# Router gate weights computed one step earlier on GpSimd, two small layer-norm operations moved to VectorE

### What is the reference?

```python
x = x + _L0_attn_ref(_layernorm(x), ...)
x = x + _L0_ffn_ref(_layernorm(x), ...)

def _layernorm(x, axis=-1, eps=1e-05):
    m = jnp.mean(x, axis=axis, keepdims=True)
    v = jnp.var(x, axis=axis, keepdims=True)
    return (x - m) / jnp.sqrt(v + eps)

# _L0_ffn_ref
gates = xf @ router_w + router_b
topv, topi = jax.lax.top_k(gates, TOP_K)          # TOP_K = 2
probs = jax.nn.softmax(topv, axis=-1)
comb = jnp.einsum('nke,nk->ne', jax.nn.one_hot(topi, E, dtype=xf.dtype), probs)
h = gelu(jnp.einsum('nd,edh->enh', xf, w1) + b1[:, None, :])
y = jnp.einsum('enh,ehd->end', h, w2) + b2[:, None, :]
moe_out = jnp.einsum('ne,end->nd', comb, y)
```

### Which lines change?

The variance plus epsilon and the negated mean of the second layer norm, each a 128x4 operation, move from GpSimd (`deviations_after`) to VectorE (the end of `prepare_residual`), as the form with a scalar operand; the tile `eps` goes. `gate_exponentials` and `gate_weights` become one function that runs for batch b+1 after `low_rows` of expert 8 of batch b. So six operations that stood behind `low_rows` of expert 0 of batch b+1 now stand ahead of `low_rows` of expert 9 of batch b. Two waits, on `final_ready` and `comb_tr`, keep the buffers of `comb` and `comb_split` safe.

```diff
@@ deviations_after
                 pool.wait_ge(x1_var, START + b + 1)
-                nc.gpsimd.tensor_tensor(var_eps[:, 0:TPB], mv[:, 0:TPB, 1], eps[:], ALU.add).then_inc(pool_link, 1)
-                nc.gpsimd.tensor_tensor(neg_mean[:], mv[:, 0:TPB, 0], minus_one[:], ALU.mult).then_inc(pool_link, 1)
-                pool.wait_ge(pool_link, START + b * POOL_LINKS + 2)
                 nc.gpsimd.tensor_tensor(rstd[:, 0:TPB], var_eps[:, 0:TPB], half_pow[:, 0:TPB], ALU.pow).then_inc(pool_link, 1)
-                pool.wait_ge(pool_link, START + b * POOL_LINKS + 3)
+                pool.wait_ge(pool_link, START + b * POOL_LINKS + 1)
                 nc.gpsimd.tensor_tensor(shift[:], neg_mean[:], rstd[:, 0:TPB], ALU.mult).then_inc(x1_rstd, 1)
...
-            def gate_exponentials(b):
+            def gate_weights(b, slot, first):
 
                 pool.wait_ge(gap_ready, START + b * 2 + 2)
                 nc.gpsimd.tensor_tensor(e_pair[:, :, 1], e_const[:], gap[:], ALU.pow).then_inc(pool_link, 1)
+                pool.wait_ge(pool_link, START + b * POOL_LINKS + 2)
+                nc.gpsimd.tensor_tensor(e_sum[:], e_pair[:, :, 0], e_pair[:, :, 1], ALU.add).then_inc(pool_link, 1)
+                pool.wait_ge(pool_link, START + b * POOL_LINKS + 3)
+                nc.gpsimd.tensor_tensor(e_sum[:], e_sum[:], minus_one[:], ALU.pow).then_inc(pool_link, 1)
                 pool.wait_ge(pool_link, START + b * POOL_LINKS + 4)
+                nc.gpsimd.tensor_tensor(prob2[:], e_pair[:], e_sum[:].unsqueeze(2).broadcast_to([P, TPB, 2]), ALU.mult).then_inc(pool_link, 1)
                 pool.wait_ge(pool_link, START + b * POOL_LINKS + 5)
+                nc.gpsimd.tensor_tensor(pick[:], pick[:], prob2[:].unsqueeze(3).broadcast_to([P, TPB, 2, NE]), ALU.mult).then_inc(pool_link, 1)
                 pool.wait_ge(pool_link, START + b * POOL_LINKS + 6)
+                nc.gpsimd.tensor_tensor(chosen[:, :, NS:], pick[:, :, 0, :], pick[:, :, 1, :], ALU.add).then_inc(pool_link, 1)
                 pool.wait_ge(pool_link, START + b * POOL_LINKS + 7)
-                pool.wait_ge(comb_tr, START + b)
+                if not first:
+
+                    pool.wait_ge(final_ready, START + b - 1)
+                    pool.wait_ge(comb_tr, START + b)
                 nc.gpsimd.tensor_tensor(comb[:, slot, :, :], chosen[:], per_scale[:].unsqueeze(2).broadcast_to([P, TPB, EXPERTS]), ALU.mult)
                 nc.gpsimd.tensor_copy(comb_split[:, :, 0:3:2, 0:EXPERTS], chosen[:].unsqueeze(2).broadcast_to([P, TPB, 2, EXPERTS])).then_inc(pool_link, 1)
-                pool.wait_ge(pool_link, START + b * POOL_LINKS + 10)
+                pool.wait_ge(pool_link, START + b * POOL_LINKS + 8)
                 nc.gpsimd.tensor_tensor(comb_split[:, :, 1, 0:EXPERTS], chosen[:], comb_split[:, :, 0, 0:EXPERTS],
                                         ALU.subtract).then_inc(comb_ready, 1)
@@ batch (GpSimd)
                     low_rows(b, slot, e)
-                    if e == 0:
-                        gate_weights(b, slot)
                     if ahead and e == 5:
                         deviations_after(b + 1)
                     if ahead and e == 8:
-                        gate_exponentials(b + 1)
+                        gate_weights(b + 1, 1 - slot, False)
 
             deviations_after(0)
-            gate_exponentials(0)
+            gate_weights(0, 0, True)
@@ prepare_residual (VectorE)
                 for t in range(TPB):
                     last = nc.vector.bn_aggr(mv[:, t, :], stats[:, t, :])
-                last.then_inc(x1_var, 1)
+                link(last)
+                link.wait()
+                nc.vector.tensor_scalar(neg_mean[:], mv[:, 0:TPB, 0], -1.0, None, ALU.mult)
+                nc.vector.tensor_scalar(var_eps[:, 0:TPB], mv[:, 0:TPB, 1], LN_EPS, None, ALU.add).then_inc(x1_var, 1)
```

More of the change, by code:

```diff
@@ L198, in attention_ffn @@
         minus_one, per_scale = sb("minus_one", [P, TPB]), sb("per_scale", [P, TPB])
-        eps = sb("eps", [P, TPB])
         prob2 = sb("prob2", [P, TPB, 2])
@@ L254, in attention_ffn @@
         SETUP_DVE = 9
-        SETUP_POOL = 11
-        POOL_LINKS = 10
+        SETUP_POOL = 10
+        POOL_LINKS = 8
         STAT_OPS = 4
@@ L444, in _ @@
             nc.gpsimd.memset(e_pair[:], 1.0).then_inc(setup_pool, 1)
-            nc.gpsimd.memset(eps[:], LN_EPS).then_inc(setup_pool, 1)
             nc.gpsimd.memset(minus_one[:], -1.0).then_inc(setup_pool, 1)
@@ L564, in gate_exponentials @@
                 pool.wait_ge(pool_link, START + b * POOL_LINKS + 4)
-                nc.gpsimd.tensor_tensor(e_sum[:], e_pair[:, :, 0], e_pair[:, :, 1], ALU.add).then_inc(pool_link, 1)
+                nc.gpsimd.tensor_tensor(prob2[:], e_pair[:], e_sum[:].unsqueeze(2).broadcast_to([P, TPB, 2]), ALU.mult).then_inc(pool_link, 1)
                 pool.wait_ge(pool_link, START + b * POOL_LINKS + 5)
-                nc.gpsimd.tensor_tensor(e_sum[:], e_sum[:], minus_one[:], ALU.pow).then_inc(pool_link, 1)
@@ L569, in gate_weights @@
-            def gate_weights(b, slot):
+                nc.gpsimd.tensor_tensor(pick[:], pick[:], prob2[:].unsqueeze(3).broadcast_to([P, TPB, 2, NE]), ALU.mult).then_inc(pool_link, 1)
                 pool.wait_ge(pool_link, START + b * POOL_LINKS + 6)
-                nc.gpsimd.tensor_tensor(prob2[:], e_pair[:], e_sum[:].unsqueeze(2).broadcast_to([P, TPB, 2]), ALU.mult).then_inc(pool_link, 1)
+                nc.gpsimd.tensor_tensor(chosen[:, :, NS:], pick[:, :, 0, :], pick[:, :, 1, :], ALU.add).then_inc(pool_link, 1)
@@ L989, in pair_steps @@
                         score_round(pair, parity, s, j, first, ahead)
-            FFN_LINKS = 8
+            FFN_LINKS = 9
             def prepare_attention(b, link):
```

### What did one profiled run look like?

How to read it: one execution, slowest core, us unless ns; L and a number is a source line. 1 busy time by engine, 2 the same in 40 slices (tenths; PEclk the granted TensorE clock), 3 DMA queues, 4 the chain that set the end, 5 groups by cost and what they waited for, 6 DMA issues and landing times.

```text
span 2126.2 us, 88106 instructions
## 1 busy us (share of the span) xinstructions
PE 2060.5 (97%) x37378; PEld 1533.8 (72%) x37378; DVE 1605.2 (75%) x3746; ACT 1514.0 (71%) x3304; POOL 1206.9 (57%) x1271
## 2 busy tenths in 40 slices
PE   3999999999999999999999999999998999999999
PEld 1677777777777777777777777777776777777776
DVE  4787787788778877877887788788874666666665
ACT  3666676766676666767666676667665888888887
POOL 5554546356345545454463455454424888888887
PEclk8999999999999999999999999999998999999999
DMA  5112211321231222113212312222112122122120
GB/s 141 33 55 67 74 56 45 85 66 46 56 91 49 56 67 75 55 45 87 65 47 63 87 45 55 67 65 65 45 55 33 22 25 30 20 27 28 25 25 11
DMA packets 255680, 114.47 MB, mean 54 GB/s; under 512 B 142218, under 2 KB 251156, under 8 KB 255348
## 3 DMA queue, kind: packets, MB, share of 16 engines
q1 hardware_dynamic: 255348, 109.60, 21.1%
HBM read 83.34 MB, written 8.39 MB: 43 GB/s over the span
## 4 chain that ended last, share of the span: by engine, by line
PE 75%; POOL 14%; issue 4%; ACT 3%; SPq 1%; DVE 1%; DMA 1%; POOLq 0%; ACTq 0%; DVEq 0%
PE ps L1312 21%; PE ps L1247 12%; PE ps L1332 10%; POOL probs_t L590 10%; PE ps L1342 8%; PE ps L1254 8%; PE ps L1265 7%; PE ps L1350 1%; ACT q_f L723 1%; PE ps L1228 1%; ACT probs L740 1%; PE ps L1203 1%; POOL rstd L556 1%; PE ps L1223 1%; ACT probs_t L746 1%
## 5 line engine op out<-in xcount | busy, mean ns | idle before, releaser
L671 ACT ACTIVATE probs<-ps,neg_max 128x512 f32<-128x512 f32 x1024 | 690.4, 686 | 352.6 <-DVE neg_max L867 352.6
L867 DVE TENSOR_REDUCE neg_max<-ps 128x1 f32<-128x512 f32 x1024 | 635.4, 682 | 151.1 <-PE ps L1254 146.6
L484 POOL TENSOR_TENSOR stat_hi<-q_twice,mask8h 128x1024 f16<-128x1024 f16 x128 | 242.5, 1895 | 655.3 <-PE ps L1254 599.8
L1312 PE MATMUL ps<-const,probs 128*128 128x128 f32 x4096 | 495.7, 274 | 1.1 <-ACT probs L671 0.9
L1312 PEld LDWEIGHTS ps<-const,probs 128*128 128x128 f32 x4096 | 452.3, 141 | 29.4 <-issue 15.3
L872 DVE COPY probs_t<-ps 128x512 f32<-128x512 f32 x512 | 339.4, 683 | 91.3 <-PE ps L1312 88.6
L590 POOL TENSOR_TENSOR probs_t<-probs,probs_t 128x1024 f16<-128x1024 f32 x160 | 338.8, 2135 | 67.1 <-ACT probs_t L746 67.0
L661 ACT ACTIVATE probs_t<-ps 128x512 f32<-128x512 f32 x512 | 278.7, 595 | 132.3 <-PE ps L1312 129.9
L1247 PE MATMUL ps<-keys,stat_hi 128*32 128x512 f16 x4096 | 317.1, 382 | 0.0
L1254 PE MATMUL ps<-rk_split,stat_rel 96*32 96x512 f16 (+2 forms) x4096 | 281.1, 339 | 0.0
L1060 DVE SCALAR_TENSOR_TENSOR keys<-ps,comb,keys 128x128 f32<-128x128 f32 x640 | 179.5, 343 | 129.2 <-PE ps L1508 127.6
(11 more groups left out here) (146 smaller groups left out, 2893.1 us busy)
## 6 DMA issues: line engine op xcount, KB each, us to landing
rv_step<-in_rv_win SPq DMA_DIRECT2D x128, 512.0 KB, 3.9
keys<-keys SPq DMA_DIRECT2D x64, 96.0 KB, 2.6
x_pair<-in_x SPq DMA_DIRECT2D x8, 512.0 KB, 4.4
q_twice<-q_hi SPq DMA_DIRECT2D x32, 128.0 KB, 2.9
q_lo_pair<-q_lo SPq DMA_DIRECT2D x32, 128.0 KB, 2.7
rel_scratch<-rel_t SPq DMA_DIRECT2D x256, 16.0 KB, 3.2
x_pair<-in_x SPq DMA_DIRECT2D x16, 256.0 KB, 3.1
x_pair<-rel_scratch SPq DMA_DIRECT2D x64, 64.0 KB, 3.9
```

What stands on the lines that cost most here:

```text
L484: nc.gpsimd.tensor_tensor(stat_hi[s % 2][:].rearrange("p a b q (l h) -> p (a b) (q l) h", h=DK), rows.unsqueeze(3).broadcast_to([P, 4, ROW ...
L671: nc.scalar.activation(probs[:, q, :], ps[:, i, :], ACT.Exp, bias=neg_max[:, q:q + 1], accum_out=row_sum[parity][:, s * QUADS + q:s * QUAD ...
L867: nc.vector.tensor_reduce(neg_max[:, q:q + 1], ps[:, i, :], op=ALU.max, axis=AX_X, negate=True).then_inc(max_done, 1)
L1312: last = nc.tensor.transpose(ps[:, bank, rt * P:(rt + 1) * P], probs[:, q, rt * P:(rt + 1) * P], ident)
```

### How fast was the old version?

| | before |
|---|---|
| median of 3 runs | 2127.99 us (2126.71 to 2129.13) |
| profiled execution, its own time | 2127.99 us |
| its span in the profile | 2126.2 us |
| TensorE busy | 2060.5 us (97%) |
| VectorE busy | 1605.2 us (75%) |
| ScalarE busy | 1514.0 us (71%) |
| GpSimd busy | 1206.9 us (57%) |
| busy from 1660 to 2080 us (420 us): TensorE, VectorE, ScalarE, GpSimd | 410.40, 275.43, 357.67, 352.28 us |
| granted TensorE clock from 1660 to 2080 us | 1.00 of full speed |

### Did it help?

Change in run time: +0.86%.

The changed kernel takes 2145.76 us (median, 2145.55 to 2148.29) against 2128.32 us: ratio 1.0086, with 1.0068 to 1.0103 as the 95% interval. It is slower by 17.4 us between the medians; the interval of the ratio is 14.5 to 21.9 us. The profiled execution took 2145.92 us, its span is 2144.1 us; TensorE was busy 2065.2 us (96%), VectorE 1624.3 us (76%), GpSimd 1203.5 us (56%).

The account below looks back on a forecast made before the run. Bound: TensorE, all but full in the feed-forward stage. 1.3 - 0.44 = about 0.9 us for each of 15 batches, +13 us; 2128.0 + 13 - 1.5 = about 2140 us, range 2133 to 2145 us.

Parts of the forecast that it names:

- What bounds the stage: Feed-forward stage: TensorE is all but full and stops once per batch, at the normalised transposes, 0.72 us each.
- the stop at `down(9)`: TensorE's multiplication for expert 9: low_rows(9) ends about 1.9 us later against 0.65 us of slack, a wait of about 1.3 us.
- the later waits do not pay the stop back: Behind down(9), the ups, ScalarE and the next batch's chain move with it, so the transposes' stop recovers nothing.
- VectorE does the two small layer-norm operations for nothing: Before the pow: both operations hide on VectorE, GpSimd starts the pow earlier, and TensorE's stop shrinks by 0.44 us per batch.
- the first batch gives back 1.5 us: First feed-forward batch: gate_weights hides in GpSimd's idle time ahead of low_rows(0) and frees low_rows(1) earlier, perhaps -1.5 us once.

### Why the direction was right and the size too small

The kernel went from 2128.32 to 2145.76 us. What made it slower is a stop of TensorE, 1.39 us in each of 15 batches: `down(9)`, its multiplication for expert 9, waits for the low half of that expert's hidden rows, `low_rows(9)`, because GpSimd now works out the gate weights first. The prediction said slower, at 2140 us with 2145 us as the upper end. It had this main cause right. It forecast 12 us more where 17.4 us were measured, and the time lies 0.8 us outside the range, which is less than the spread of the runs; but the sum behind it had two wrong terms. Point by point:

- **What bounds the stage: right.** TensorE has almost no idle time in the feed-forward stage, so its stops alone set the time. Batch by batch, all that changed is three distances between the starts of its groups.
- **The main cause, the stop at `down(9)`: right, and 0.1 us too small.** The six GpSimd operations on the gate weights, 1.8 us, were put ahead of the low half of expert 9, for which TensorE had only 0.65 us of slack. The forecast was 1.3 us per batch, the measured stop 1.39 us. With this move alone, the layer-norm operations left on GpSimd, the kernel took 2150.48 us against 2129.28 us (ratio 1.0103), more than the whole loss. With the gate function one place later, behind that low half, the rest of the change in place, the stop moved to `down(0)`, the next multiplication, and fell to 0.75 us, and the kernel took 2135.26 us. The slack had been counted up to the end of the subtraction, but TensorE starts 0.13 us after that end (1725.28 and 1725.41 us in one batch), so 0.52 us of it were real: the low half comes 1.9 us later, and 1.9 - 0.52 is the stop.
- **That the later waits do not pay the stop back: right.** With the gate move alone the step to the transposes of the normalised rows, where TensorE waits once in each batch, stayed as long as it was (2.23 against 2.24 us from start to start).
- **That VectorE does the two small layer-norm operations for nothing, which saves 0.44 us per batch: wrong, and the step that counts.** It saved 0.22 us. The prediction saw that VectorE had its variances 1 us before GpSimd was free, and took the operations at their size, 128x4. But GpSimd is in the middle of a 2.13 us subtraction then, and the first of the two, a tensor_scalar from SBUF (the on-chip memory that holds the tiles) to SBUF, lasted until that ended: 1962 ns on average, while the second, of the same size and started 0.06 us before that end, took 156 ns. In each of 13 batches the first ended 0.02 to 0.03 us behind GpSimd's operation, also with the layer-norm operations moved alone, where GpSimd had less left and it took 1184 ns. So the variances came 0.1 us after GpSimd was free instead of a microsecond before. GpSimd waited 0.17 us for them, and TensorE stood 0.48 us at `second_biases`, the matmuls that add the experts' second biases, which wait for the same semaphore. The distance to the transposes of the normalised rows fell by 0.71 us, most of which only made up for that. Moved alone in this form, the two operations gave 3.0 us (ratio 0.9986). Moved alone as tensor_reduce over one element (epsilon left out), they took 157 and 147 ns beside the same running subtraction, the stop at `second_biases` was gone, a batch was 0.43 us shorter and the kernel took 2121.68 us (ratio 0.9968). The Trainium skill, in "SBUF — State Buffer", section "Who interferes with whom", says that a tensor_scalar can enter a two-port mode in which it contends with GpSimd for an exclusively held pair of ports, and that a tensor_reduce on this chip never does; these durations agree with both. By that rule the first operation ends with the subtraction at the earliest, and the trace has it 0.02 to 0.03 us behind.
- **That `second_biases` also waits for the semaphore of the variances (`x1_var`) was left out.** In the old kernel its matmuls start at 1704.55 us, 0.84 us after the variances (1703.71 us), so a delay of the semaphore beyond that stops TensorE directly, not only through GpSimd.
- **That the first batch gives back 1.5 us: wrong, it gives nothing.** The low half of expert 1 does come 1.6 us earlier there, but TensorE does not wait for it: from GpSimd's first pow of the stage to the first transposes of the gate weights, the changed kernel and all four variants of it took 24.2 to 24.3 us, with the gate weights moved or not. Only the old kernel's profiled execution took 26.03 us, and there TensorE's granted clock was at 0.58 of full speed from 1630 to 1634 us (most of it at the lower level, 1.2 GHz), against 1.00 (2.4 GHz) in the changed kernel's at the same point.

The sum with measured terms: 1.39 - 0.22 = 1.17 us in each of 15 batches is 17.5 us, and nothing in the first; 17.4 us was measured. The forecast's terms were 15 x (1.3 - 0.44) - 1.5 = 11.4 us. Of the 6.1 us between the two, 3.3 are the overrated gain (15 x 0.22), 1.5 the first batch, and 1.3 the stop at `down(9)` (15 x 0.09).

### What carries over to other kernels?

Before operations are put ahead of another one on an engine that is not the bottleneck, read when the bottleneck engine starts the work that needs the delayed result: the cost is what they take minus that slack, here 1.39 us of 1.9 per batch, in 15 batches, although no engine has more work. When a small operation moves to VectorE, look at what GpSimd runs at that moment and choose a form that does not wait for it. And list every wait on the semaphore that moves with it, not only the one that the move is for.

### What did the runs show of the hardware that was not expected?

- A 128x4 tensor_scalar on VectorE, SBUF to SBUF, that started during a GpSimd operation that reads and writes SBUF lasted until 0.02 to 0.03 us behind that operation's end: 1962 ns on average with 1.9 to 2.0 us of it left, 1184 ns with 1.1 to 1.2 us left. A second one that started 0.06 us before that end took 156 ns, and a 128x4 tensor_reduce in the same place, with 1.1 to 1.2 us left, 157 ns. The old kernel shows a wait of this kind in two other operations (1690 to 2110 us). Its 128x8 cast from uint32 to float32 ended 0.03 us behind GpSimd's running operation in each of 13 batches, its 128x512 addition with both inputs in SBUF 0.55 us behind; an addition of the same size with one input in PSUM (where TensorE writes its results) took 692 ns:

```profile
L1010 DVE TENSOR_TENSOR keys<-q_f,bo_row 128x512 f32<-128x512 f32 x13 | 25.0, 1924 | 0.4
L1039 DVE CAST top_f<-top_i 128x8 f32<-128x8 uint32 x13 | 18.5, 1425 | 0.5
...
L1008 DVE TENSOR_TENSOR q_f<-ps,x_pair 128x512 f32<-128x512 f32 x13 | 9.0, 692 | 3.6 <-DVE keys L1060 3.5
```

- When TensorE's clock comes back to full after an idle stretch differs between executions of the same code: by 54 us in one profile and by 62 us in the other (0.68 and 0.50 of full speed on average from 40 to 60 us), which put the second 1.7 us behind.
